# Transposing the feed-forward's quantised activations by DMA instead of by TensorE

### What is the reference?

```python
def act_quant(x):
    scale = 127.0 / jnp.clip(jnp.max(jnp.abs(x), axis=-1, keepdims=True), 1e-05)
    return jnp.clip(jnp.round(x * scale), -128, 127) / scale

def bit_linear(x, w):                       # xq and wq are the quantised x and w
    return jnp.einsum('bsd,hd->bsh', xq, wq)

h = bit_linear(x, w1)                       # 256 -> 1024
h = silu(depthwise_conv1d(h, conv_w, conv_b))
x = x + bit_linear(h, w2)                   # 1024 -> 256
```

### Which lines change?

F5 is no longer an event of TensorE with a PSUM bank and a ScalarE copy. SyncE waits until nb is written and issues one transposing DMA from nb to nT[:, t] (128 x 1024 bf16, 256 KB). VectorE writes nb for the second tile only after the first transfer has landed (before: after TensorE had transposed it), and F6 waits for both transfers. Because F5 no longer takes a bank, the events of an iteration that take one are 99 instead of 101, and the banks are dealt out anew by the same rule: 35 instead of 21 of them go round seven banks instead of eight. The first transfer of an iteration also waits until the F6 before it has read nT.

```diff
--- before.py
+++ after.py
@@ -57,7 +57,7 @@
 
 
 BANKED = ("S", "T", "PV", "qp", "q", "lnT", "out", "y", "A2", "Aq", "Ak", "Av", "AS", "AT", "APV",
-          "F2", "F3", "F4", "F5", "F6", "WS")
+          "F2", "F3", "F4", "F6", "WS")
 PAIRED = ("T", "PV", "qp", "q", "lnT", "out", "A2", "Aq", "Ak", "Av", "AT", "F2")
 
 ORDER = [
@@ -169,7 +169,7 @@
 
 def freed_by_act(e):
 
-    return e[0] in ("S", "F4", "F5")
+    return e[0] in ("S", "F4")
 
 
 
@@ -186,7 +186,15 @@
 
 
 def n_moved_a(e):
-    return {"EX": 1, "F4b": 2, "F5": 1}.get(e[0], 0)
+    return {"EX": 1, "F4b": 2}.get(e[0], 0)
+
+
+def _after(l, e):
+    return sum(n_full(x) for x in l[l.index(e) + 1:])
+
+
+AFTER_F6 = {2: _after(LISTS[2], ("F6",)), NG - 1: _after(LISTS[2], ("F6",)),
+            NG: _after(LISTS[NG - 1], ("F6",)), NG + 1: _after(LISTS[NG], ("F6",))}
 
 
 class Iteration:
@@ -367,7 +375,8 @@
         xh_done, f_steps, xq_done = sem("xh_done"), sem("f_steps"), sem("xq_done")
         conv_mid, tap, tanh_done, s_done = sem("conv_mid"), sem("conv_tap"), sem("tanh_done"), sem("s_done")
         g_steps, sc_done, c2_done, nf_done, n_done = sem("g_steps"), sem("sc_done"), sem("c2_done"), sem("nf_done"), sem("n_done")
-        out_in = sem("out_in")
+        nT_in = [sem("nT_in0"), sem("nT_in1")]
+        out_in, sp_passed = sem("out_in"), sem("sp_passed")
 
         block = st.enter_context(nc.Block())
         rows2 = lambda t: t.rearrange("(t p) d -> p t d", p=P)
@@ -443,12 +452,21 @@
                         for h in range(8):
                             r = slice(E2 * h, E2 * h + E2)
                             sp.dma_start(kd[r, h], k2[r]).then_inc(kd_in, 16)
+                    elif k == "F5":
+
+                        sp.wait_ge(n_done, 2 * i + (e[1] - 3))
+                        sp.sem_inc(sp_passed, 1)
+                        if e[1] == 0:
+                            sp.wait_ge(full, it.before(n_full, -AFTER_F6[it.key]))
+                            sp.sem_inc(sp_passed, 1)
+                        sp.dma_start_transpose(nT[:, e[1]], nb[:].rearrange("p (k t) -> p k t", k=NM)).then_inc(nT_in[e[1]], 16)
                     elif k == "F6":
                         sp.wait_ge(moved_d, it.thru(n_moved_d, e))
                         sp.dma_start(rows2(out[bass.ds((i - 2) * GT, GT), :]), yo[:]).then_inc(out_in, 16)
                     elif k == "A7b" and it.key < NG:
 
                         sp.wait_ge(x2_done, i)
+                        sp.sem_inc(sp_passed, 1)
                         if it.key == 2:
 
                             sp.wait_ge(out_in, 16 * i - 16)
@@ -655,9 +673,6 @@
                             last = act.activation(nf[:, c * 512:(c + 1) * 512], ps[it.bank(("F4", t, c))][:], ACT.Identity,
                                                   scale=sc2[:, t:t + 1], bias=magic[:, 0:1])
                             last.then_inc(moved_a, 1)
-                    elif k == "F5":
-                        act.wait_ge(full, it.thru(n_full, e))
-                        act.activation(nT[:, e[1]], bank[:].bitcast(BF16).rearrange("p (k t) -> p k t", k=NM), ACT.Copy).then_inc(moved_a, 1)
                     elif k == "W" and e[1] < 3:
                         j = e[1]
                         act.wait_ge(stage_in, (16, 32, 80)[j])
@@ -842,7 +857,7 @@
 
                         dve.wait_ge(moved_a, it.thru(n_moved_a, ("F4b", t)))
                         if t == 1:
-                            dve.wait_ge(full, it.thru(n_full, ("F5", 0)))
+                            dve.wait_ge(nT_in[0], 16 * i - 16)
                         dve.tensor_scalar(nb[:], nf[:], MAGIC, None, ALU.subtract).then_inc(n_done, 1)
                     elif k == "F6":
                         dve.wait_ge(full, it.thru(n_full, e))
@@ -1084,14 +1099,9 @@
                             pe.wait_ge(s_done, 4 * i - 4)
                         for j in range(4):
                             last = pe.transpose(bank[:, j * P:(j + 1) * P], sT[:, 4 * c + j, t * P:(t + 1) * P], ident[:])
-                    elif k == "F5":
-                        t = e[1]
-                        pe.wait_ge(n_done, 2 * i + (t - 3))
-                        bb = bank[:].bitcast(BF16)
-                        for j in range(NM):
-                            last = pe.transpose(bb[:, j * P:(j + 1) * P], nb[:, j * P:(j + 1) * P], identb[:])
                     elif k == "F6":
-                        pe.wait_ge(moved_a, it.thru(n_moved_a, ("F5", 1)))
+                        for t in range(2):
+                            pe.wait_ge(nT_in[t], 16 * i - 16)
                         for t in range(2):
                             for j in range(NM):
                                 last = pe.matmul(bank[:, t * D:(t + 1) * D], nT[:, t, j, :], t2[:, j, :], start=(j == 0), stop=(j == NM - 1))
```

### Where does the old version spend its time?

One profiled execution on the slowest core, in us unless ns is written; L12 is line 12 of the kernel. 1 busy time (PEld: TensorE's weight loads), 2 busy tenths in 40 slices (PEclk: granted clock), 3 DMA queues, 4 the chain that ended last, 5 costly groups with the idle time before them and its releaser, 6 DMA issues.

```text
span 1662.2 us, 45403 instructions
## 1 busy us (share of the span) xinstructions
PE 1528.9 (92%) x16068; PEld 1320.8 (79%) x16068; DVE 1375.7 (83%) x2719; ACT 1195.5 (72%) x2684; POOL 702.3 (42%) x1134
## 2 busy tenths in 40 slices
PE   3889999999999999999999999999999999999743
PEld 2778888888888888788888888888888888888632
DVE  5768889798998979799797989989797988989564
ACT  4765787777777778777777877777687787777443
POOL 3334363635445363544526353453625345362420
PEclk8999999999999999999999999999999999999876
DMA  5221010101001010100101010100101010010000
GB/s 150 82 78 45 25 43 21 60 20 59 21 25 37 21 60 20 60 20 24 37 21 60 20 60 20 34 27 21 60 20 60 20 34 28 20 40 8 14 13 7
DMA packets 59766, 62.06 MB, mean 37 GB/s; under 512 B 5648, under 2 KB 56976, under 8 KB 59536
## 3 DMA queue, kind: packets, MB, share of 16 engines
q1 hardware_dynamic: 59536, 58.92, 11.9%
HBM read 50.51 MB, written 4.19 MB: 33 GB/s over the span
## 4 chain that ended last, share of the span: by engine, by line
PE 85%; DVE 5%; ACT 5%; issue 2%; POOL 2%; SPq 0%; DMA 0%; DVEq 0%; ACTq 0%; POOLq 0%
PE bank L911 52%; PE bank L981 7%; PE bank L956 6%; PE bank L1007 4%; PE bank L1079 3%; PE bank L1051 3%; PE bank L1097 2%; PE bank L1059 2%; PE bank L1086 2%; PE bank L1069 1%; PE bank L1040 1%; ACT c_hi L558 1%; PE bank L1024 1%; PE bank L1092 1%; ACT pT_hi L590 1%
## 5 line engine op out<-in xcount | busy, mean ns | idle before, releaser
L503 POOL TENSOR_TENSOR E<-E,rden 128x512 f32<-128x512 f32 x256 | 265.3, 1039 | 559.5 <-DVE rden L717 559.3
L911 PE MATMUL bank<-pT_hi,c_hi 128*128 128x256 f16 x1024 | 280.9, 274 | 9.1 <-ACT E L617 8.2
L911 PE MATMUL bank<-c_hi,qp_hi 128*128 128x256 f16 x1024 | 283.2, 277 | 3.5 <-DVE qp_lo L696 3.3
L911 PE MATMUL bank<-c_lo,qp_hi 128*128 128x256 f16 x1024 | 283.3, 277 | 0.0
L911 PE MATMUL bank<-c_hi,qp_lo 128*128 128x256 f16 x1024 | 283.1, 277 | 0.0
L911 PE MATMUL bank<-pT_lo,c_hi 128*128 128x256 f16 x1024 | 280.2, 274 | 0.0
L911 PE MATMUL bank<-pT_hi,c_lo 128*128 128x256 f16 x1024 | 280.1, 274 | 0.0
L593 ACT ACTIVATE o_hi<-bank 128x512 f16<-128x512 f32 x256 | 153.3, 599 | 164.7 <-PE bank L911 162.5
L617 ACT ACTIVATE E<-bank,nmax 128x256 f32<-128x256 f32 x512 | 238.1, 479 | 15.7 <-DVE nmax L712 15.3
L590 ACT ACTIVATE pT_hi<-bank 128x512 f16<-128x512 f32 x256 | 152.9, 597 | 105.6 <-PE bank L981 105.4
L696 DVE TENSOR_TENSOR o_lo<-bank,o_hi 128x512 f16<-128x512 f32 x256 | 174.7, 687 | 50.5 <-ACT o_hi L593 47.5
(11 more groups left out here) (183 smaller groups left out, 4123.3 us busy)
## 6 DMA issues: line engine op xcount, KB each, us to landing
cst<-in_ctx_n SPq DMA_DIRECT2D x64, 256.0 KB, 2.8
cst<-in_ctx_t SPq DMA_DIRECT2D x64, 256.0 KB, 4.0
xin<-in_x SPq DMA_DIRECT2D x16, 256.0 KB, 3.5
x<-in_x SPq DMA_DIRECT2D x16, 256.0 KB, 2.7
kd<-k SPq DMA_DIRECT2D x128, 32.0 KB, 2.0
out_dram<-yo SPq DMA_DIRECT2D x16, 256.0 KB, 3.1
sT<-in_wq SPq DMA_DIRECT2D x4, 256.0 KB, 7.2
o_hi<-in_wkT SPq DMA_DIRECT2D x4, 256.0 KB, 5.7
```

The lines of the kernel that those rows point to most:

```text
L503: pool.tensor_tensor(E[:, slot], E[:, slot], rden[:, slot, :].unsqueeze(2).broadcast_to([P, 2, NK]), ALU.mult).then_inc(scaled, 1)
L911: last = pe.matmul(o, a, b, start=(k == 0), stop=(k == n - 1))
```

### How fast was the old version?

| | |
|---|---|
| time, median of 3 runs | 1672.14 us (1666.43 to 1679.75) |
| span of the profiled execution | 1662.2 us |
| TensorE matmul busy | 1528.9 us (92%) |
| VectorE busy | 1375.7 us (83%) |
| ScalarE busy | 1195.5 us (72%) |
| GpSimd busy | 702.3 us (42%) |
| share of TensorE in the chain that ended last | 85% |
| DMA queue of the loads and stores, share of 16 engines | 11.9% |

### What was predicted before the run?

TensorE was taken to bound the kernel; +10 us in the full iterations, +12 in the last and +9 in the last but one gave +31, about 1703 us. Weighing shorter transfers more, it forecast 1695 us, range 1661 to 1765 us.

### Did it help?

Slower: a run takes 4.0% more time than it did.

The changed kernel takes 1738.23 us (median of 4 runs, 1733.18 to 1743.32) against 1672.27 us (1666.43 to 1679.75) for the kernel before: a ratio of 1.0395, 95% interval 1.0352 to 1.0437. It is slower by 4%. The profiled executions have 1741.5 and 1662.2 us, 79.3 us apart.

A forecast was written before the change was run, and what follows sets the result against it.

The forecast's parts named there:

- TensorE bounds the kernel, and 0.9 us an iteration leave the chain: Full iterations: two groups of eight TensorE transposes, 0.45 us each, leave the chain of waits, 12.5 us in 14 iterations.
- The transfer takes 8 us: Each transposing transfer of 256 KB: estimated at about twice a plain load's 4.0 us, because two-byte elements scatter across partitions.
- The second transfer has 6.4 us and starts when nb, its source, is written: Before the second feed-forward matmul: 6.4 us hide the second transfer, so at 8 us TensorE waits 1.6 us an iteration.
- The drain, where no other group's work hides the transfers, costs 21 us: Last two iterations: transfers lie bare, so the last one's matmuls start 12 us later, and 9 us for the one before.
- a transfer that lands like a plain one: Both transfers: at 4 us full iterations keep their 12.5 us, the end costs 5 to 6 us, total 1665 us.

### Why was the prediction wrong in size, and what the runs showed?

The forecast was slower, 1695 us in a range of 1661 to 1765, a gain of 0.9 us an iteration by the transposes that leave TensorE, against a slow transfer. The kernel is slower, at 1738.23 us, and inside the range, but the rise is 66 us and not 23, and it does not come from where it was expected. That the direction was right is in part luck: it rested on a duration of the transfer that was wrong.

**Main cause.** The second transposing transfer of an iteration is issued 4.0 us late and behind two 256 KB context loads, because SyncE issues in the order of its list. TensorE then stands 2.7 us an iteration on average, and its clock falls around that wait. With both transfers issued where their source is written, and nothing else moved, the ratio falls from 1.0395 to 1.0087 (1683.1 us). The second cause is that taking two events out of the deal of PSUM banks gives two TensorE groups banks that ScalarE frees late; with the banks dealt as before and nothing else changed, the ratio is 1.0191 (1698.76 us). With both put right it is 0.990 (0.9871 to 0.9929), 1650.58 us.

**TensorE bounds the kernel, and 0.9 us an iteration leave the chain: right.** With both costs taken away an iteration is 1.08 us shorter than before the change, 95.59 against 96.67 us.

**The transfer takes 8 us: wrong, it takes 3.1.** This was the term that the forecast rested on: twice the 4.0 us of a plain load, and no run shows the doubling. The median of 32 transfers of 128 x 1024 bf16 is 3.1 us from issue to landing, of which SyncE is occupied 1.23 us; in the kernel that issues both where their source is written none of the 32 took over 3.2 us. The Trainium skill, "Advanced Engine Details and Errata", section "X-Bar Transpose (TRN2)", says that on this chip transposing transfers are as fast as regular ones. The traces agree: the plain context loads of as many bytes land in 2.8 and 3.3 us. The Trainium skill, "VectorE: DVE Perf Modes", section "The three transpose paths", gives 1309 ns for one 128x128 block by DMA, and eight times that is an estimate of 10.5 us. The trace does not bear the multiplication out: eight blocks in one instruction land in 3.1 us.

**The second transfer has 6.4 us and starts when nb, its source, is written: wrong, and this step lost the most.** In an iteration in the middle of the trace it starts 4.0 us after nb (1015.90 to 1019.89) and then takes 5.1 us behind the two loads, 9.1 us together, so TensorE stands 2.97 us. SyncE's wait for c_lo, a tile of GpSimd that must be done before the loads, uses 2.7 us (to 1018.61), issuing the two loads 1.3 us, and the longer landing 2 us. With the transfer between that wait and the loads, 2.9 us after nb, TensorE did not wait for it at all, and the kernel took 1690.09 us. The step took the end of nb for the start of the transfer, although the pair of context loads stands between the two in SyncE's list.

**The new deal of banks: not counted.** Two of TensorE's groups of matmuls now get banks that ScalarE frees late. The waits it adds are 0.8 and 0.7 us an iteration, 18.2 us in twelve iterations. By ratio it costs 2.0 points when the transfer is late (1.0395 against 1.0191) and 1.9 when it is early (1.0087 against 0.990). The waits alone are 1.3 points, as an estimate over 14 iterations; a part of the rest is the clock of the next point.

**TensorE's clock: not counted.** The new idle stretches lower the granted clock around them. By twelve iterations, TensorE's busy time is 92.83 us an iteration in the kernel before without its transposes (93.73 - 0.90), and 95.61 with both costs, 93.98 with the late transfer alone, 93.48 with the new deal alone and 92.93 with neither. The excess is 2.78, 1.15, 0.65 and 0.10 us. Most of it is the clock: of its busy time TensorE spends 6.17, 3.59, 1.99 and 1.57 us an iteration at 1.2 GHz in place of 2.4, against 1.38 us in the kernel before, and half of such time is lost, so 2.4, 1.1, 0.3 and 0.1 us more than before the change. Both costs together lose more to the clock than the sum of each alone. In the changed kernel the sixteen matmuls behind the wait for nT take 3.22 to 3.57 us in eleven of twelve iterations; with the old deal and the transfer as late they take 1.91 us in six of twelve, behind waits of 1.5 to 3.0 us. In the changed kernel waits of 1.5 and 1.7 us already had matmuls of 3.3 and 3.5 us behind them.

**The drain, where no other group's work hides the transfers, costs 21 us: wrong by its size.** In the last iteration the second matmuls of the feed-forward start 7.3 us after the first nb ends (1727.16 to 1734.46) in place of 4.64, so 2.7 us later and not 12. The whole part behind the thirteenth store of the output is 200.1 us against 198.3.

**Why the total came out inside the range.** Two errors partly cancelled: a transfer 4.9 us too long hid that it would be issued late. With a transfer of 3.1 us that starts when nb is written, the same sum would have forecast a faster kernel. The alternative that the prediction named, a transfer that lands like a plain one, gave 1665 us; a transfer with nothing ahead did land like that, but the kernel comes below it only with the order and the banks mended, at 1650.58 us.

What stays open: why a transfer right behind two loads lands now in 3.6 to 4.0 us and now in 5.0 to 5.5 us, as it does in the changed kernel and with the old banks alike; and why the clock loses more with both costs than with each alone. No run tells it.

### What carries over to other kernels?

When work moves to a queue that issues in order, ask what stands ahead of it there and what that waits for, and how many bytes go just in front; the duration of the transfer is only the last term. When an event drops out of a rotation of buffers, list who inherits whose buffer and who frees it: a deal of banks by count is changed by every event taken out. And short waits of TensorE can cost more than their own length, since the clock can fall around them.

### What did the runs show of the hardware?

- A transposing transfer between SBUF buffers of 128 x 1024 bf16 lands in 3.1 us (3.0 to 3.2 in the three kernels that issue it ahead of the loads), and occupies SyncE's queue 1.23 us, against a median of 0.39 and 0.41 us for the two plain context loads of 256 KB. 32 of them add 33,792 packets on their queue (59,536 to 93,328) for 8.4 MB, so about 250 bytes a packet.
- Right behind two plain loads of 256 KB it takes 3.6 to 5.5 us (26 transfers in two kernels). Issued ahead of the same loads it takes 3.1 us.
- The loop's turn, from one iteration to the next, leaves TensorE idle for 2.2 to 3.4 us in every one of the twelve iterations of all six kernels. Behind it the clock fell to 1.2 GHz in five of twelve iterations of the kernel before and in eight of the changed kernel. In the kernel before, the same 2.67 us of idle time was followed by the lower clock in one iteration (it ended at 696.2 us) and by the full clock in another (at 987.3 us).
